# A fused two-layer decoder on one core: fills of the experts' token buffer, the block list and the last norms are moved

### What is the reference?

```python
def _L1_ffn_ref(x, router_w, router_b, gate_w, up_w, down_w):
    logits = jnp.einsum('bth,eh->bte', x, router_w) + router_b
    topv, topi = jax.lax.top_k(logits, 2)
    gates = jax.nn.softmax(topv, axis=-1)
    def body(acc, inputs):
        e, gw, uw, dw = inputs
        w = jnp.sum(gates * (topi == e), axis=-1)
        h = jax.nn.silu(jnp.einsum('bth,fh->btf', x, gw)) * jnp.einsum('bth,fh->btf', x, uw)
        y = jnp.einsum('btf,hf->bth', h, dw)
        return (acc + y * w[..., None], None)
    out, _ = jax.lax.scan(body, jnp.zeros_like(x), (jnp.arange(8), gate_w, up_w, down_w))
    return out

x = _layernorm(x + _L0_attn_ref(x, ...), axis=-1)                 # first line
x = _layernorm(x + _L0_xattn_ref(x, ctx_1024, ctx_1024), axis=-1) # first line
x = _layernorm(x + _L0_ffn_ref(x, ...), axis=-1)                  # f0: 64 chosen tokens of every 512
x = _layernorm(x + _L1_attn_ref(x, ...), axis=-1)                 # second line
x = _layernorm(x + _L1_xattn_ref(ctx_1024, ctx_1024, x, ...), axis=-1) # second line
x = _layernorm(x + _L1_ffn_ref(x, ...), axis=-1)                  # experts
```

### Which lines change?

Four things are moved. (1) The fill of experts_x is no longer nine DMAs (eight of 16 spaces each, one of a single space), five of them beside the first line and four behind the selection (f0's projection), but 129 DMAs of one space each, one per step of the second line from its step 4, all from GpSimd's queue. (2) The list of the other 30 blocks is computed in six pieces between the first blocks, and no longer as a whole before block 0. (3) Nine filler matmuls of TensorE ahead of the experts go. (4) The norms of chunks 0 and 1 are made as those of chunks 2 and 3 were: statistics on VectorE (chunk 0's ahead of step 31, chunk 1's behind the blocks), the root on GpSimd and the scaling on ScalarE, both behind the blocks.

```diff
-    FILLS = 9
+    FILLS = SPACES + 1
     def fill(self, eng, n):
-        rows, first = 16, n * 16 * P
-        spaces = min(16, self.SPACES + 1 - 16 * n)
-        src = g.io["pad"].rearrange("(a r) w -> a (r w)", r=rows).unsqueeze(0).to_broadcast([spaces, P // rows, rows * XW])
-        eng.dma_start(self.xs[first:first + spaces * P, :].rearrange("(n a r) w -> n a (r w)", a=P // rows, r=rows), src)\
-           .then_inc(self.filled.sem, 16)
+        eng.dma_start(self.xs[n * P:(n + 1) * P, :].rearrange("(a r) w -> a (r w)", r=8),
+                      self.g.io["pad"].rearrange("(a r) w -> a (r w)", r=8)).then_inc(self.filled.sem, 16)
...
     # place_vector
         if part == 0:
-            self.first_blocks(t)
-        if part == 2:
-            self.other_blocks(t)
+            for _ in self.first_blocks(t):
+                pass
...
     # other_blocks, list_blocks: a "yield" after the count, the running sum, the comparison,
     # the two products and the first of the two sums
...
     # scalar
-        for c in range(2, NC):
+        for c in range(NC):
             self.norm(act, c)
...
     # vector
+        lists = self.other_blocks(t)
-        def earlier(j):
+        def between(j):
+            if 1 <= j < self.AHEAD - 1:
+                next(lists, None)
             c, n = divmod(j - 27, 6)
...
             if n < 4:
                 self.add_back(t, c, [n])
-            if n == 4:
-                moments(g, t, [x[:, i, :] for i in range(TC)], g.rstd)
-            if n == 5:
-                for i in range(TC):
-                    last = nc.vector.tensor_scalar(self.result[:, c * TC + i, :], x[:, i, :], g.meanvar[:, i, 0:1],
-                                                   g.rstd[:, i:i + 1], ALU.subtract, ALU.mult)
-                last.then_inc(self.normed.sem, 1)
+            if j == 31:
+                self.count_back(t, 0)
...
-        for c in (2, 3):
-            dve.wait_ge(*self.back[c].at(16))
-            self.add_back(t, c, range(TC))
+        for c in range(1, NC):
+            if c >= 2:
+                dve.wait_ge(*self.back[c].at(16))
+                self.add_back(t, c, range(TC))
+            self.count_back(t, c)
...
     # gpsimd
-        for c in (2, 3):
+        for c in range(NC):
             self.root(pool, c)
...
     # tensor program, ahead of the experts
-            g.keep_busy(6, 9)
             experts.tensor(pe)
...
     # GpSimd program: first line
-                if step >= 112 and step % 8 == 0:
-                    experts.fill(pool, step // 8 - 14)
     # behind split_f0
-            for n in range(5, experts.FILLS):
-                experts.fill(pool, n)
     # second line
+                if 4 <= step - second_base < 4 + experts.FILLS:
+                    experts.fill(pool, step - second_base - 4)
             for m in range(6, 16):
                 experts.scatter(pool, m)
-                if m == 14:
+                if m == 15:
                     post_x1.root(pool, NC - 1)
```

More of the change, by code:

```diff
@@ L1736, in __init__ @@
         self.result = g.XT[:, :].rearrange("p (n d) -> p n d", d=D)
-    FILLS = 9
+    FILLS = SPACES + 1
     def fill(self, eng, n):
-        g = self.g
-        rows, first = 16, n * 16 * P
-        spaces = min(16, self.SPACES + 1 - 16 * n)
-        src = g.io["pad"].rearrange("(a r) w -> a (r w)", r=rows).unsqueeze(0).to_broadcast([spaces, P // rows, rows * XW])
-        eng.dma_start(self.xs[first:first + spaces * P, :].rearrange("(n a r) w -> n a (r w)", a=P // rows, r=rows), src)\
-           .then_inc(self.filled.sem, 16)
+        eng.dma_start(self.xs[n * P:(n + 1) * P, :].rearrange("(a r) w -> a (r w)", r=8),
+                      self.g.io["pad"].rearrange("(a r) w -> a (r w)", r=8)).then_inc(self.filled.sem, 16)
     def place_tensor(self, pe, part):
@@ L1822, in first_blocks @@
         t.done(nc.vector.tensor_copy(self.base[:, :], g.expert_blocks[:, :]))
-        self.list_blocks(t, EX, 0, self.AHEAD)
+        yield from self.list_blocks(t, EX, 0, self.AHEAD)
         t.done(nc.vector.tensor_tensor(self.least[:, :], self.until[:, 0:EX], n, ALU.subtract))
@@ L1834, in other_blocks @@
         t.done(nc.vector.tensor_tensor(self.count[:, :], self.end[:, :], self.start[:, :], ALU.subtract))
-        self.list_blocks(t, 2 * EX, self.AHEAD, self.BLOCKS)
+        yield
+        yield from self.list_blocks(t, 2 * EX, self.AHEAD, self.BLOCKS)
     def list_blocks(self, t, n, first, end):
@@ L2062, in norm @@
         g, nc = self.g, self.g.nc
-        act.wait_ge(*self.rooted.at(4 * (c - 1)))
+        act.wait_ge(*self.rooted.at(4 * (c + 1)))
         for i in range(TC):
@@ L2117, in earlier @@
                 return
-            x = g.X[:, c * TC:(c + 1) * TC, :]
             if n == 0:
@@ L2124, in earlier, with count_back @@
                 self.add_back(t, c, [n])
-            if n == 4:
-                moments(g, t, [x[:, i, :] for i in range(TC)], g.rstd)
-            if n == 5:
-                for i in range(TC):
-                    last = nc.vector.tensor_scalar(self.result[:, c * TC + i, :], x[:, i, :], g.meanvar[:, i, 0:1],
-                                                   g.rstd[:, i:i + 1], ALU.subtract, ALU.mult)
-                last.then_inc(self.normed.sem, 1)
-        self.steps(dve, step, earlier, loop=(10, 26))
-        for c in (2, 3):
-            dve.wait_ge(*self.back[c].at(16))
-            self.add_back(t, c, range(TC))
[L2139 to L2144, removed]
+            if j == 31:
+                self.count_back(t, 0)
+        self.steps(dve, step, between, loop=(10, 26))
+        for c in range(1, NC):
[3 more added lines that the diff above has]
+            self.count_back(t, c)
+    def count_back(self, t, c):
+        g, nc = self.g, self.g.nc
+        if c >= 2:
+            nc.vector.wait_ge(*self.rooted.at(4 * (c - 1)))
+        for i in range(TC):
+            last = nc.vector.bn_stats(g.stats[:, c % 2 * TC + i, :], g.X[:, c * TC + i, :])
+        t.done(last)
+        for i in range(TC):
+            last = nc.vector.bn_aggr(g.meanvar[:, c % 2 * TC + i, :], g.stats[:, c % 2 * TC + i, :])
+        last.then_inc(self.summed.sem, 1)
     def root(self, pool, c):
@@ L2149, in root @@
         n = slice(c % 2 * TC, c % 2 * TC + TC)
-        scale, offset, first = g.scale[c // 2][:, n], g.offset[c // 2][:, n], 4 * (c - 2)
-        pool.wait_ge(*self.summed.at(c - 1))
+        scale, offset, first = g.scale[c // 2][:, n], g.offset[c // 2][:, n], 4 * c
+        pool.wait_ge(*self.summed.at(c + 1))
         nc.gpsimd.tensor_scalar(scale, g.meanvar[:, n, 1], EPS, None, ALU.add).then_inc(self.rooted.sem, 1)
```

### What does the profiler show before the change?

How to read it: one execution, slowest core, us unless ns; L and a number is a source line. 1 busy time by engine, 2 the same in 40 slices (tenths; PEclk the granted TensorE clock), 3 DMA queues, 4 the chain that set the end, 5 groups by cost and what they waited for, 6 DMA issues and landing times. The chain is left out here.

```text
span 945.4 us, 20111 instructions
## 1 busy us (share of the span) xinstructions
PE 756.0 (80%) x6906; PEld 394.1 (42%) x6936; DVE 588.7 (62%) x1886; ACT 465.0 (49%) x726; POOL 273.5 (29%) x505
## 2 busy tenths in 40 slices
PE   2788888999994872988677998889988955999870
PEld 1223333444432541444441333233333334999870
DVE  2578877666663731325528987777777545556772
ACT  1147676555554320231832767665655722566531
POOL 3356633323110030100231123412310173633331
PEclk8689999999996886579895999899999977999985
DMA  6444643444341136100262222222211251211202
GB/s 140 103 118 130 174 118 79 127 112 134 111 158 45 34 104 165 39 3 0 69 159 61 76 63 76 63 68 69 59 52 57 91 184 45 65 51 49 77 23 89
DMA packets 67065, 81.38 MB, mean 86 GB/s; under 512 B 19844, under 2 KB 52996, under 8 KB 66720
## 3 DMA queue, kind: packets, MB, share of 16 engines
q1 hardware_dynamic: 61512, 56.85, 21.8%
q0 software_dynamic: 5296, 22.98, 7.9%
q10 hardware_dynamic: 168, 0.39, 0.2%
HBM read 60.15 MB, written 29.43 MB: 95 GB/s over the span
## 5 line engine op out<-in xcount | busy, mean ns | idle before, releaser
L747 ACT ACTIVATE BIG<-PS 128x1024 f32<-128x1024 f32 (+2 forms) x288 | 259.5, 905 | 193.0 <-PE PS L685 89.8
L789 DVE TENSOR_REDUCE MS<-PS 128x2 f32<-128x512 f32 (+2 forms) x448 | 248.3, 591 | 136.1 <-PE PS L634 79.1
L617 PE MATMUL PS<-BIG 62*128 62x256 bf16 (+1 forms) x1088 | 201.3, 278 | 69.0 <-DVE MS L789 18.2
L624 PE MATMUL PS<-BIG 64*128 64x256 bf16 (+1 forms) x1088 | 188.3, 273 | 6.4 <-DMA BIG<-MT 6.4
L685 PE MATMUL PS<-BIG,VA 128*32 128x256 f32 (+1 forms) x2176 | 168.4, 384 | 4.5 <-ACT OT L739 4.5
L617 PEld LDWEIGHTS PS<-BIG 62*128 62x128 bf16 x1088 | 68.2, 95 | 214.2 <-issue 82.5
L860 POOL CAST MB<-MS 128x16 bf16<-128x16 f32 (+1 forms) x72 | 14.2, 197 | 270.3 <-DVE MS L789 149.3
L1975 PE MATMUL PS<-OT,VA 128*128 128x128 f32 x624 | 82.1, 279 | 1.5 <-ACT OT L2034 1.5
L1975 PEld LDWEIGHTS PS<-OT,VA 128*128 128x128 f32 x624 | 77.6, 196 | 2.0 <-ACT OT L2034 2.0
L685 PEld LDWEIGHTS PS<-BIG,VA 128*32 128x32 f32 x2176 | 44.2, 110 | 76.7 <-issue 64.4
L624 PEld LDWEIGHTS PS<-BIG 64*128 64x128 bf16 x1088 | 63.2, 95 | 15.4 <-DMA BIG<-MT 7.5
(11 more groups left out here) (270 smaller groups left out, 1050.6 us busy)
## 6 DMA issues: line engine op xcount, KB each, us to landing
experts_x<-in_pad POOLq DMA_DIRECT2D x8, 1152.0 KB, 8.8
rows_q<-parts SPq DMA_DIRECT2D x32, 192.0 KB, 2.4
rows_k<-parts SPq DMA_DIRECT2D x32, 192.0 KB, 2.7
BIG<-rows_q SPq DMA_DIRECT2D x64, 96.0 KB
BIG<-rows_k SPq DMA_DIRECT2D x62, 96.0 KB
BIG<-rows_q SPq DMA_DIRECT2D x64, 64.0 KB
BIG<-in_ex_w SPq DMA_DIRECT2D x16, 256.0 KB
BIG<-rows_k SPq DMA_DIRECT2D x62, 64.0 KB
```

Source lines behind the costliest of these rows:

```text
L617: return nc.tensor.matmul(bank[:, first:first + kw], g.Q6[b.buf][rows, u, qt * P:(qt + 1) * P], g.K6[b.buf][rows, u, 0:kw], start=start, s ...
L624: return nc.tensor.matmul(g.bank[2 * (v % 2) + a][:, core.offset[kt]:core.offset[kt] + n], g.K6[b.buf][rows, v, kt * P:(kt + 1) * P], g.Q6 ...
L747: nc.scalar.activation(g.PT[v // 2 % 2][:, 2 * (v % 2):2 * (v % 2) + 2, 0:w], g.bank2[v % 2][:, :, 0:w], ACT.Exp, scale=SCALE).then_inc(se ...
L789: nc.vector.tensor_reduce(g.MS[:, 0:n, a, u], self.ring_bank["mx", step, a][:, 0:n * w] .rearrange("p (n k) -> p n k", n=n), axis=AX_X, op ...
```

### How long did it take before?

| | |
|---|---|
| time, median of 3 runs | 951.31 us (947.54 to 957.23) |
| the profiled execution's own time | 947.26 us |
| its span | 945.4 us |
| PE busy | 756.0 us (80%) |
| DVE busy | 588.7 us (62%) |
| ACT busy | 465.0 us (49%) |
| POOL busy | 273.5 us (29%) |
| mean granted TensorE clock | 0.882 of full |
| experts_x<-in_pad in the page's DMA issues | x8 of 1152.0 KB, 8.8 us to landing |

### Faster or slower?

The edit saved 2.8% of the run time.

The kernel with the change takes 925.72 us (median of 4 runs, 920.99 to 928.56), beside 950.67 us before (947.54 to 957.23): a ratio of 0.9724 (95% interval 0.9658 to 0.9789), faster by 2.8%. The profiled execution took 925.51 us and its span is 923.7 us.

A forecast was written before the change was run, and what follows sets the result against it. No one engine was taken to bound the kernel where the change acts, but four waits with TensorE idle behind them. The terms, 9 + 3 + 4 + 5 - 2 = 19 us off 951.3, gave 932 us, range 923 to 943.

The forecast's parts named there:

- The writes ahead of f0: Ahead of f0's projection: without the big fills SyncE's eight writes issue in some 4 us, TensorE starts about 9 us earlier.
- The end of the first line: At the first line's end, TensorE waits 5.12 us for BIG<-MT while big fills move: 3 us come back.
- The block list: Start of the experts: TensorE idles 8.26 us for VectorE, about 6 us of it the list; 4 us counted.
- The norms of chunks 0 and 1: Last blocks: norms on VectorE cost TensorE 6.4 us; 5 us come back under the loads of chunks 2 and 3.
- The second line: 129 GpSimd issues in the second line can make the casts of the maxima late: 2 us charged.
- The rival that the forecast feared: Second line: GpSimd's issues ahead of its casts, half of 129 holding a step up, 962 us; slower by over 1%: 0.04.

### Why was the prediction right in time and direction, and where it missed?

The forecast was 932 us (923 to 943) and faster by over 1%; measured were 925.72 us for 950.67.

**The main cause.** The change moved the fills of the experts' buffer out of the way of transfers that TensorE was waiting for. With the fills alone moved the kernel took 934.15 us for 954.54 (ratio 0.9776); with everything else changed and the fills left in place it took 948.35 (0.9948). The forecast named this as the largest part, 12 of 21 us won. The whole gain of 25 us is larger than the 19 of the sum; the terms below say where.

**The writes ahead of f0 (9 us forecast).** The forecast read SyncE's eight writes, which took 11.46 us to issue, as held up by four big fills (three of 1152 KB and one of 72, 3.5 MB in all). That held: with the fills moved, the writes took 4.21 us and TensorE's wait fell from 15.70 to 5.30 us, 10.4 us. The forecast saw the delay in the issue alone. One issue did take 7.43 us, but most writes also landed over 12 us after their issue, where they land in 2.0 without the fills. Only these four fills moved, to where nothing else is transferred, gave a ratio of 0.9838 (0.9722 to 0.9954) by itself. Moved instead by about 50 us to a place where f0's last 2 KB transfers were still due, they gave nothing (1.0002): TensorE's wait of 15.7 us fell to 5.2, and another of 9.2 us arose. So it is the place against the next small transfer that counts.

**The end of the first line (3 us forecast).** This term was mis-sized. The forecast took only part of a wait of 5.12 us, and saw no price behind it. The trace gives 6.8 us: the wait went whole, and TensorE's granted clock, which had fallen to 0.51 during it and stayed there for some 4 us of matmuls, stayed at 1.00. Over the profiled kernels the landmark ahead of f0 comes 4.3 to 9.8 us earlier with these fills gone, and 0 to 2.9 us later with them in place, so a single trace measures this term to some 3 us only.

**The block list (4 us forecast).** The step held. TensorE's wait for VectorE ahead of the first down-product fell from 8.26 to 2.33 us, and with the fillers gone the placing of the last tokens came 2.2 us later against the landmark before it, because TensorE's matmuls around it ran at half clock (eight of them take 2.08 us after and 1.16 before). From the last routing to block 0's product it is 10.5 us after and 14.2 before: 3.7 us. Putting the fillers back alone gave 923.00 us, not told apart from 925.72. The gain is not all kept: the first load that needs the last scattered tokens ends a wait of 3.98 us after and 1.94 before, since GpSimd's scatters and not VectorE set its time: in both traces it ends 5 us behind the start of the last scatter.

**The norms of chunks 0 and 1 (5 us forecast).** Mis-sized, by one of its four waits: 3.5 us came back, TensorE's waits in the last blocks going from 6.4 to 2.9 us. The forecast gave all four waits to the norms, but one of them, 1.96 us, came behind VectorE standing 3.3 us for the returned rows of chunk 0. That is still there after: VectorE stands 3.4 us, TensorE 2.1. A wait "for VectorE" should be followed one step further, to what VectorE waited for.

**The second line (2 us charged).** Fair, and at the edge of what can be read: from its first cast to the last routing it takes 281.4 to 284.8 us in the three traces with 129 fills, and 280.2 to 282.8 us in the four with none in it. Nine big fills there, one at a time, gave 926.03 us, not told apart from 129 small ones, though the one trace of it takes 286.7 us for the line. The rival that the forecast feared, GpSimd's casts coming late behind its issues (962 us), did not arise: GpSimd was busy 61 us longer, and what grew of the waits behind it is small: ScalarE's for GpSimd in the norms from 12.7 to 13.6 us in all, TensorE's for ScalarE behind them from 2.8 to 3.7.

**What the sum left out.** Two things. The end of the program became 2.3 us shorter, which no term held (below). Against it, a stretch between f0 and the second line that takes 7.4 us at the full clock took 12.8 at the low one in the profiled execution after. So it did in four of the eight kernels that were traced, with old and new fills alike: it follows neither the fills nor their place, and what tips it no run shows. The Trainium skill, "TensorE: Matmul & The Clock Gate", Part 1, says that the clock follows recent activity and that the point where it changes differs from run to run. By that, one kernel could show either time; each kernel has one trace here, so no run shows it.

**How a small transfer comes to wait for a large one.** In the kernel before, SyncE's writes of rows_f and GpSimd's fills were under way together. What the two queues moved between 355 and 361 us (q0 is the queue of the fills, q1 that of the writes; packets, MB, share of the 16 DMA engines' time):

```profile
q0 software_dynamic: 72, 1.92, 98.9%
q1 hardware_dynamic: 72, 0.02, 1.3%
```

For each packet of a fill exactly one of the writes went through, but the fills' packets carried about 100 times the bytes and took nearly all the time. With the fills all but done, the writes' queue moved 2046 packets in the next 4 us. The Trainium skill, "DMA: Bandwidth & Descriptors", section "Queues, rings and completion order", says that each DMA engine takes turns between its queues, a packet at a time; the trace agrees, 72 packets to 72. With packets of such different size, turns taken fairly starve the writes.

For the smallest transfers this is not the whole. At the end of the first line the 4 KB transfers were issued by 280.87 us, and between 280 and 285 us 78 packets of the fills moved and none of theirs. With the fills right behind GpSimd's part of f0, the last 2 KB transfers were issued in the usual time, by 403.83, and TensorE had them at 413.20, after a wait of 9.20 us. Both are late after their issue and not at it; what holds them there is open.

### What carries over to other kernels?

The background transfers here cost nothing that these runs resolve by their bytes, and much by their moment: look for the next stage that begins with a small transfer, and keep several big ones from being issued together ahead of it. The engine that issues them can run ahead of the others, as GpSimd did here, so "behind its part" of a stage is not behind the stage; a wait for the stage's last result was what made the difference between 0 and 1.6%. Price a removed wait with the clock that fell during it, and follow a wait for an engine to what that engine waited for.

### What did the runs show of the hardware that was not expected?

One fill of 1152 KB lands in 8.8 us (median) beside the first line and f0, and in 6.4 us one at a time in the second line. Fills issued together wait for one another: the three issued in 1.53 us landed after 6.3, 10.2 and 12.4 us. Eight big fills among the second line's loads, one at a time, cost TensorE 0.4 us of waiting for BIG<-MT in all; those three cost it 5.1 us and its clock.

From the start of the last scaling to the end of the span it is 8.7 us in all five kernels with nine fills, and 6.3 us in all three with 129, wherever the fills stand. These 2.3 us are part of the gain of after (21.8 us at the end for 19.4 at the last scaling). The traces show what stands there: a drain of GpSimd's queue, which begins 0.3 us ahead of the last scaling and behind whose end the program ends. Before and then after (ns, and start in us):

```profile
L2313 POOLq DRAIN  x1: 8747/8747/8747, 936.4 to 936.4; - x1
```

```profile
L2319 POOLq DRAIN  x1: 6377/6377/6377, 917.0 to 917.0; - x1
```

It takes 8.75 us in the five kernels with nine fills and 6.38 in the three with 129, and the last output has landed 5.0 and 2.6 us before the end. GpSimd issues 112 transfers in the first and 232 in the second; no run was made for it, and why the drain is shorter there is open.
